# GPS layer on one core: seven expert tiles from the first seven token tiles, and the list of places by products of marks

### Which function is being tuned?

```python
x = x + _L0_gnn_ref(xn, edge_index, ...) + _L0_mix_ref(xn[None], ...)[0]
x = x + _L0_ffn_ref(_layernorm(x, axis=-1)[None], router_w, w1, w2)[0]
...
def _L0_ffn_ref(hidden_states, router_w, w1, w2):
    flat = hidden_states.reshape(B * S, H)
    probs = jax.nn.softmax(flat @ router_w.T, axis=-1)
    topk_probs, topk_idx = jax.lax.top_k(probs, TOP_K)          # 2 of 8
    importance = probs.sum(axis=0)
    running = 1 + (1.0 - DECAY) * (importance - 1) + EPS
    balanced = topk_probs / running[topk_idx]
    balanced = balanced / balanced.sum(axis=-1, keepdims=True)
    h = jax.nn.silu(jnp.einsum('th,eih->tei', flat, w1))        # 768 -> 256
    outs = jnp.einsum('tei,ehi->teh', h, w2)                    # 256 -> 768
    sel = jnp.take_along_axis(outs, topk_idx[:, :, None], axis=1)
    return (sel * balanced[..., None]).sum(axis=1)
```

### What does the change do?

The groups become 7 and 3 token tiles. Seven slots (`NE`) are filled from full expert tiles of the first group alone, gathered from a DRAM copy of its rows of their own (`early_d`); the other twenty take the rest once all tokens are routed, and that second routing stands on DVE and TensorE between the first expert tiles. The list of places is a sum over tokens of products of two marks (row and column), the column's mark times the token's number, accumulated in PSUM. Normalized rows stand in `x1` itself, once its own write to `out` has landed. The bias of the second attention is added with the eviction of `o2T`, the division takes one DVE instruction for five tiles, and the router's eight columns stand beside the first half of the `fin` weights (`wuo0`). In the first seven slots ACT makes the copies that DVE makes in the others. The diff, cut to its core:

```diff
         NS = 2 * NT + E - 1
         KT = NT
-        TABLE_W = (E - 1) * KT + NS
-        GROUPS = [range(6), range(6, NT)]
+        TABLE_W = E * KT
+        GA = 7
+        GROUPS = [range(GA), range(GA, NT)]
+        NE = -(-(2 * GA * P - E * (P - 1)) // P)
+        EARLY_S, LATE_S = range(NE), range(NE, NS)
+        hot_row = at("hot_row", 105472, [P, 2, GA, P])
+        hot_col = at("hot_col", 112640, [P, 2, GA, TABLE_W])
+        col_hot = at("col_hot", 117120, [P, NS - NE, TABLE_W])
...
             load_w2(0), load_w2(1)
             for g, tiles in enumerate(GROUPS):
                 sp.wait_ge(row_done, g + 1)
                 for t in tiles:
                     sp.wait_ge(y2_done, t + 1)
-                    sp.dma_start(y_d[t * P:(t + 1) * P, :], yrow[:, t, :]).then_inc(y_out, 16)
-            sp.wait_ge(sum_begun, 16 * NT)
+                    r = slice(t * P, (t + 1) * P)
+                    if g == 0:
+                        sp.dma_start(early_d[r, :], x1[:, t, :]).then_inc(y_out[0], 16)
+                for t in tiles:
+                    r = slice(t * P, (t + 1) * P)
+                    sp.dma_start(y_d[r, :], x1[:, t, :]).then_inc(y_out[1], 16)
...
-            pool.wait_ge(list_blank, 16)
...
-            for g, tiles in enumerate(GROUPS):
-                pool.wait_ge(placed, g + 1)
-                for t in tiles:
-                    for k in range(2):
-                        n = rows(t)
-                        pool.indirect_dma_start(list_d, bass.IndirectOffsetOnAxis(ap=place[0:n, k, t:t + 1], axis=0),
-                                                token_no[0:n, t:t + 1], None,
-                                                bounds_check=P * TABLE_W - 1).then_inc(listed_out, 16)
-            pool.wait_ge(listed_out, 16 * 2 * NT)
-            pool.dma_start(listed, list_d.rearrange("(p c) o -> p (c o)", c=TABLE_W)).then_inc(list_in, 16)
             pool.wait_ge(pad_out, 16)
-            pool.wait_ge(y_out, 16 * NT)
+
+            def fetch(s):
...
+                rows_d, last = (early_d, GA * P - 1) if s < NE else (y_d, T + P - 1)
+                pool.indirect_dma_start(xs[s % XS][:, :], None, rows_d,
+                                        bass.IndirectOffsetOnAxis(ap=token_ix[:, s:s + 1], axis=0),
+                                        bounds_check=last).then_inc(xs_in[s % XS], 16)
+
+            pool.wait_ge(y_out[0], 16 * GA)
             pool.wait_ge(rows_known, 1)
-
-            def fetch(s):
...
             for s in range(NS):
                 if s + XS < NS:
+                    if s + XS == NE:
+                        pool.wait_ge(y_out[1], 16 * NT)
+                        pool.wait_ge(rows_known, 2)
                     finished(pool, "xT2", s, 1)
                     pool.wait_ge(gate_done, s + 1)
                     fetch(s + XS)
+                if s == NE:
+                    pool.wait_ge(sums_known, 1)
                 evacuated(pool, "y", s, 0), evacuated(pool, "y", s, 1)
                 if s:
                     pool.wait_ge(sum_out, 16 * s)
-                pool.indirect_dma_start(out, bass.IndirectOffsetOnAxis(ap=sum_ix[:, s:s + 1], axis=0),
+                target = token_ix if s < NE else sum_ix
+                pool.indirect_dma_start(out, bass.IndirectOffsetOnAxis(ap=target[:, s:s + 1], axis=0),
                                         yout[s % YO][:, :], None, compute_op=ALU.add,
...
+                act.wait_ge(sum_begun[g], 16 * len(GROUPS[g]))
                 for t in GROUPS[g]:
-                    nc.scalar.activation(yrow[:, t, 0:D], x1[:, t, :], ACT.Identity, scale=rs2[:, t:t + 1],
+                    nc.scalar.activation(x1[:, t, 0:D], x1[:, t, 0:D], ACT.Identity, scale=rs2[:, t:t + 1],
...
-                for d in range(5):
-                    ins = nc.vector.scalar_tensor_tensor(
-                        out=o2[:, 5 * i + d, h * C2:(h + 1) * C2], in0=pv[:, d, 0:C2], scalar=rec[:, d:d + 1],
-                        in1=b2_r[:, h * C2:(h + 1) * C2], op0=ALU.mult, op1=ALU.add)
-                    step(ins) if d < 4 else ins.then_inc(free("agg2", h, i), 1)
+                nc.vector.tensor_tensor(o2[:, 5 * i:5 * (i + 1), h * C2:(h + 1) * C2], pv[:, :, 0:C2],
+                                        rec[:, :].unsqueeze(2).broadcast_to([P, 5, C2]), ALU.mult).then_inc(free("agg2", h, i), 1)
...
+            def marks(g):
+
+                n = len(GROUPS[g])
+                for k in range(2):
+                    nc.vector.tensor_tensor(hot_row[:, k, 0:n, :], from_zero.unsqueeze(1).broadcast_to([P, n, P]),
+                                            chosen[g][:, k, 0, :].unsqueeze(2).broadcast_to([P, n, P]), ALU.is_equal)
+                    for i, t in enumerate(GROUPS[g]):
+                        ins = nc.vector.tensor_scalar(hot_col[:, k, i, :], columns, chosen[g][:, k, 1, i:i + 1],
+                                                      slot_no[:, t:t + 1], ALU.is_equal, ALU.mult)
+                    ins.then_inc(hot_done, 1)
...
+                hot = col_hot[:, 0:len(slots), :]
+                step(nc.vector.tensor_tensor(hot, columns.unsqueeze(1).broadcast_to([P, len(slots), TABLE_W]),
+                                             column[:, r].unsqueeze(2).broadcast_to([P, len(slots), TABLE_W]), ALU.is_equal))
...
+            def entries(slots):
+                r, hot = slice(slots[0], slots[-1] + 1), col_hot[:, 0:len(slots), :]
+                step(nc.vector.tensor_tensor(hot, hot, listed.unsqueeze(1).broadcast_to([P, len(slots), TABLE_W]), ALU.mult))
+                step(nc.vector.tensor_reduce(out=row_f[:, r], in_=hot, op=ALU.add, axis=AX.X))
...
+            dve.wait_ge(pad_out, 16)
+            for t in GROUPS[0]:
+                residual(t)
+            inv_std_begin(mv3, span(0))
+            residual(GA)
+            shifted(0)
+            residual(GA + 1)
+            two_largest(0)
+            residual(GA + 2)
+            inv_std_begin(mv3, span(1))
+            places(0)
+            marks(0)
+            early_order()
+            b = finished(dve, "list", 0)
+            nc.vector.tensor_copy(listed, b[:, 0:TABLE_W]).then_inc(free("list", 0), 1)
+            evacuated(dve, "list", 0)
+            entries(EARLY_S)
+            nc.vector.tensor_scalar(token_ix[:, 0:NE], row_f[:, 0:NE], -1.0, None, ALU.add).then_inc(rows_known, 1)
+            shifted(1)
+            spare_places()
+            two_largest(1)
+            balances()
+            gates(0), gates(1)
+            places(1)
+            nc.vector.tensor_copy(spare, finished(dve, "spare")[:, 0:E]).then_inc(free("spare"), 1)
+            evacuated(dve, "spare")
+            marks(1)
+            gates(2), gates(3)
+            late_order()
+            b = finished(dve, "list", 1)
+            nc.vector.tensor_tensor(listed, listed, b[:, 0:TABLE_W], ALU.add).then_inc(free("list", 1), 1)
+            evacuated(dve, "list", 1)
+            entries(LATE_S)
+            r = slice(NE, NS)
+            step(nc.vector.tensor_scalar(empty[:, r], row_f[:, r], 0.0, slot_no[:, NT:NT + 1], ALU.is_equal, ALU.mult))
+            nc.vector.scalar_tensor_tensor(out=token_ix[:, r], in0=row_f[:, r], scalar=-1.0, in1=empty[:, r],
+                                           op0=ALU.add, op1=ALU.add).then_inc(rows_known, 1)
+            gates(4), gates(5)
...
-                        if hf == 0:
-                            evacuated(pe, "pre", len(PRE) - 1)
-                            for k in range(2):
-                                ins = mm(b[:, HALF:HALF + E], o2T[(t - 1) % 2][:, k, :], wuo_rw[:, k, :], k == 0, k == 1)
+                            w = wuo0[:, k, :] if hf == 0 else wuo[:, k, HALF:D]
+                            ins = mm(b[:, 0:w.shape[1]], o2T[(t - 1) % 2][:, k, :], w, k == 0, k == 1)
...
+            def listing(g):
+                b = take(pe, "list", g)
+                for k in range(2):
+                    pe.wait_ge(hot_done, 2 * g + k + 1)
+                    for i, t in enumerate(GROUPS[g]):
+                        n = rows(t)
+                        ins = mm(b[:, 0:TABLE_W], hot_row[0:n, k, i, :], hot_col[0:n, k, i, :], k == 0 and i == 0,
+                                 k == 1 and i == len(GROUPS[g]) - 1)
+                ins.then_inc(full("list", g), 1)
...
+            for t in range(NT + 1):
                 fin_step(t)
-            pe.wait_ge(numbers_done, 14)
+            pe.wait_ge(numbers_done, 12)
             ranks(0)
-            fin_step(NT)
-            ranks(1)
-            pe.wait_ge(prob_done, len(GROUPS))
-            b = take(pe, "imp")
-            for t in range(NT):
-                ins = mm(b[:, 0:E], ones[0:rows(t), :], prob[0:rows(t), t, :], t == 0, t == NT - 1)
-            ins.then_inc(full("imp"), 1)
-            pe.wait_ge(spare_found, 1)
-            b = take(pe, "spare")
-            for e in range(E):
-                ins = mm(b[:, e:e + 1], matches[:, e, :], slot_no[:, 0:1], True, True)
```

(138 more changed lines are left out.)

205 lines of the change are left out of this document (112 added, 93 removed).

### What did one profiled run look like?

One profiled execution on the slowest core, in us unless ns is written; L12 is line 12 of the kernel. 1 busy time (PEld: TensorE's weight loads), 2 busy tenths in 40 slices (PEclk: granted clock), 3 DMA queues, 4 the chain that ended last, 5 costly groups with the idle time before them and its releaser, 6 DMA issues.

```text
span 1125.7 us, 14698 instructions
## 1 busy us (share of the span) xinstructions
PE 974.6 (87%) x5256; PEld 831.3 (74%) x5256; DVE 674.3 (60%) x1681; ACT 417.4 (37%) x658; POOL 408.6 (36%) x322
## 2 busy tenths in 40 slices
PE   3999988999999977964999989997789538999993
PEld 3898657776879977964999989896666436776772
DVE  7679997205643224678988868757957554333331
ACT  2544110333320003355788856438733302222220
POOL 3168888888888750003000000000000442344341
PEclk9999997899999988995999999868989558999997
DMA  9986456322544493114000000470054432656653
GB/s 294 220 202 161 78 114 168 62 24 1 113 65 76 84 266 132 25 43 177 13 15 1 1 1 1 154 269 13 1 177 173 138 129 50 133 115 121 129 119 56
DMA packets 77379, 115.77 MB, mean 103 GB/s; under 512 B 33089, under 2 KB 51899, under 8 KB 77309
## 3 DMA queue, kind: packets, MB, share of 16 engines
q0 software_dynamic: 36048, 40.48, 21.7%
q1 hardware_dynamic: 41261, 74.36, 20.4%
HBM read 85.18 MB, written 29.63 MB: 102 GB/s over the span
## 4 chain that ended last, share of the span: by engine, by line
PE 27%; DMA 15%; DVE 11%; issue 6%; ACT 3%; POOL 2%; another core or an unknown queue 1%; POOLq 0%; DVEq 0%; ACTq 0%
PE bank L1665 15%; DMA out<-yout,sb_negq 13%; PE bank L1904 9%; DVE pbuf L1408 3%; DVE pbuf L1397 3%; DVE sb_before L1342 2%; DMA cnt<-table 2%; PE bank L1676 1%; ACT h L988 1%; PE bank L1951 1%; ACT vbuf L1002 1%; POOL cnt L684 1%; DVE o L1443 1%; PE bank L1841 1%
## 5 line engine op out<-in xcount | busy, mean ns | idle before, releaser
L668 POOL DMA_INDIRECT table<-match_n,slot_ix x168 | 279.5, 1664 | 91.6 <-issue 47.2
L1904 PE MATMUL bank<-h,pbuf 128*128 128x193 f32 (+1 forms) x1200 | 189.8, 320 | 19.5 <-DVE pbuf L1408 18.9
L1904 PEld LDWEIGHTS bank<-h,pbuf 128*128 128x128 f32 x1200 | 182.9, 198 | 26.3 <-DVE pbuf L1408 23.7
L724 POOL DMA_INDIRECT list_d<-sb_wk,sb_negq x20 | 19.9, 993 | 331.9 <-DVE sb_negq L1561 326.4
L1342 DVE CUSTOM_DVE_ANT_0 sb_before<-a_row,pen 128x1280 bf16<-128x1280 f32 x60 | 89.4, 1491 | 18.7 <-ACT pen L945 12.5
L1206 DVE SCALAR_TENSOR_TENSOR junk_k<-keyrow,key,sb_before 128x384 uint8<-128x384 f32 x168 | 92.9, 615 | 9.1 <-DMA keyrow<-key_d 8.0
L1665 PE MATMUL bank<-xnT_hi,w_hi 128*128 128x512 f32 (+1 forms) x216 | 86.2, 399 | 10.6 <-issue 7.0
L1011 ACT ACTIVATE pbuf<-pbuf 128x1280 f32<-128x1280 f32 x60 | 76.7, 1278 | 42.4 <-DVE pbuf L1397 42.4
L1408 DVE SCALAR_TENSOR_TENSOR pbuf<-pbuf,cnt 128x1280 f32<-128x1280 f32 x60 | 88.8, 1487 | 0.0
L1665 PE MATMUL bank<-w_hi,xnT_hi 128*128 128x384 f32 x240 | 83.1, 346 | 0.0
L1665 PE MATMUL bank<-w_hi,xnT_lo 128*128 128x384 f32 x240 | 81.4, 339 | 0.0
(11 more groups left out here) (330 smaller groups left out, 1876.3 us busy)
## 6 DMA issues: line engine op xcount, KB each, us to landing
keyrow<-key_d SPq DMA_DIRECT2D x28, 384.0 KB
cnt<-table POOLq DMA_DIRECT2D x20, 320.0 KB, 8.9
w_all<-in_w1T SPq DMA_DIRECT2D x8, 768.0 KB
w_all<-in_w2T SPq DMA_DIRECT2D x8, 768.0 KB
u_row<-m_d POOLq DMA_DIRECT2D x8, 640.0 KB, 6.4
w_raw<-in_kqvT SPq DMA_DIRECT2D x4, 1152.0 KB, 16.9
y_d<-yrow SPq DMA_DIRECT2D x10, 388.0 KB
acc_d<-ubuf SPq DMA_DIRECT2D x20, 192.0 KB, 2.8
```

The source lines that it names most:

```text
L668: pool.indirect_dma_start(table[i], bass.IndirectOffsetOnAxis(ap=slot_ix[:, g:g + 1], axis=0), match_n[:, g:g + 1], None, compute_op=ALU.a ...
L724: pool.indirect_dma_start(list_d, bass.IndirectOffsetOnAxis(ap=place[0:n, k, t:t + 1], axis=0), token_no[0:n, t:t + 1], None, bounds_check ...
L1904: ins = nc.tensor.matmul(b[:, d * stride:d * stride + chans + 1], score[:, dt * P:(dt + 1) * P], h_t[:, st, h, 0:chans + 1], start=st == 0 ...
```

### How fast was the old version?

| | |
|---|---|
| median of 3 runs | 1131.01 us |
| profiled execution, its own time | 1127.45 us |
| its span | 1125.7 us |
| mean granted TensorE clock | 0.905 |
| PE busy | 974.6 us (87%) |
| DVE busy | 674.3 us (60%) |
| ACT busy | 417.4 us (37%) |
| POOL busy | 408.6 us (36%) |

### What did the forecast say?

The prediction took the kernel to end on a serial chain of 27 expert tile additions, with TensorE nearly as limiting. A first gather 32 us earlier, less 4 us before the first addition, gave 1131 - 28 = 1103 us, range 1094 to 1115.

### Did it help?

Change in run time: -3.5%.

The changed kernel takes 1090.21 us (median of 4 runs, 1085.66 to 1094.71), the kernel before, run beside it, 1131.63 us: ratio 0.9648, interval 0.9611 to 0.9685.

The account below looks back on a forecast made before the run.

Parts of the forecast that it names:

- The loop can't be shortened, only started sooner: Closing chain of 27 expert tile additions: the change keeps all tiles and products, so only its start moves earlier.
- The period given, 6.25 us: Closing chain of expert tiles: 26 periods between first and last addition take 162.6 us, 6.25 us each.
- The second routing's 30 us of DVE hide behind the early tiles: Late places on DVE during the first expert tiles: some 30 us of work, hidden.
- The first gather starts 32 us sooner: GpSimd's first gather of expert rows: issued near 890 us instead of 922.21 us, 32 us earlier.
- the end of the seventh token tile's residual at 860: Last projection: with the router product merged into the wide one, the seventh tile's residual should end near 860 us.
- the choices at 872: First routing: the choices of seven token tiles finish at 872 us, against 875.9 us for six before.
- the part of the shorter products: Last projection on TensorE: merging the narrow router product into the wide one removes 0.51 us a token tile.
- 4 us more from gather to first addition: First gather to first addition: 24.5 us before, plus 4 us for shared transfers, spare places and ranking on TensorE.
- a loop starved to 7.5 us a tile: Expert tile loop: late routing and doubled row writes cost 34 us, giving 1137 us; slower by over 1%: 0.04.

### Why was the prediction right in its direction and too small?

The main cause of the measured 41.4 us (1131.63 to 1090.21, ratio 0.9648, 0.9611 to 0.9685) is that seven expert tiles no longer wait for the second routing: with this split alone undone the kernel takes 1112.39 us, so the split is 22.2 us (20 to 24 by other ways to compare the same runs). The second part is the cheaper last projection, which alone takes the kernel before from 1129.84 to 1117.48 us, 12.4 us. What is left, some 5 to 7 us, is the marks, the groups of seven and three tiles, and ACT's copies together; they were not tried one by one.

- "The loop can't be shortened, only started sooner": right. From first to last addition of the 27 expert tiles 168.8 us before and 168.75 after; 168.8 to 172.5 in seven profiles, without an order that follows the edits. The period given, 6.25 us, was wrong for a miscounted issue: 168.8 us are 26 periods of 6.49.
- "The second routing's 30 us of DVE hide behind the early tiles": right, with 3.4 us to spare. The late indices were written at 925.34 us, and the first gather that uses them was issued at 928.76 without a wait.
- "The first gather starts 32 us sooner", the first term that failed. The sum put the end of the seventh token tile's residual at 860, the choices at 872 and the gather at 890 us of the profile before, and had no entry for the cheaper divisions. The changed kernel's profile reads 858.5, 871.0 and 890.1, which looks like a hit and is none: this execution was 6.2 us late before it came to any of it, by chance (the unchanged kernel, profiled a second time, was 7.3 us late at the same point). Less these 6.2 us they are 852.2, 864.8 and 883.8. Counted from the begin of the second attention, which lies ahead of all edits on the path, the first gather moved from 157.3 to 119.0 us, by 38.4: 6.4 us more than forecast, or 4.7 against the second profile of the kernel before (155.7). The seventh residual alone holds 7.8 us of it; behind it the path is longer than forecast, as the gather waited 1.35 us with its indices ready for the early rows' write to DRAM.
- The missing entry is measured: the kernel before with the cheap division alone has its first residual 8.6 us sooner (67.6 us after the begin of the second attention, 76.2 in both profiles of before) and its sixth 11.3. Of the 8.6 us, 4.0 are work: four divisions of 0.9 us for 2.0. 1.3 are a wait that the edit relaxes, since the first transposes wait for the divisions of their own five tiles only. The other 3.3 us, and all 2.7 behind them, go with TensorE's clock. Before, it stood idle for 3.13 us ahead of the last projection and then ran 6 us at a granted 0.51; with the cheap division it kept 1.00, and the first four products of the last projection took 1.56 us instead of 2.93. I counted the part of the shorter products (0.51 us a token tile, where 3.25 us became 2.83, 0.42) and none of this. Nor do the reasons given add up to the 860: before, the residual ended at 866.6 us, and seven times 0.51 less is 863. So 3 us without a source hid part of the missing 11.3.
- "4 us more from gather to first addition", the second term that failed: wrong in sign. The distance went from 24.5 to 22.9 us, so 5.6 us of the miss are here. The reasons given for the 4 us held: the second copy of the rows delays the landing of the first gather by 2.6 us (6.7 us, 4.1 with the copy written later), and spare places and the second ranking take TensorE 2.6 us (905.04 to 907.64) ahead of the first result. What the sum lacked is the gain against them: before, TensorE waited 3.5 us for a copy that DVE made after its long extraction, and ran the first 24 products in 7.97 us at a granted 0.72 (7.07 us in the second profile); after, ACT makes the copy and they take 5.79 us. With the split undone, where neither the second copy of the rows nor the second ranking stands between, the distance is 18.4 us, 6.1 less than before.
- That the marks bring an earlier gather by themselves is not shown. With the split undone, the kernel that has them starts its first gather after 144.4 us; the kernel before with the cheaper last projection, which keeps the indexed writes, after 141.5. But the latter also has other groups, and its first gather waits for the rows of three slots, not of all. What the marks cost against indexed writes inside the split was not tried.

6.4 us, 5.6 us and 1 us after the last addition make the 13 us of the miss, by the first profile of the kernel before; by the second they are 4.7, 4.6 and 1.3, and the loop 3.5, so the parts are good to 1 to 3 us each. The rival of the prediction, a loop starved to 7.5 us a tile, didn't come: TensorE was busy for 60.00 of 60 us in it.

### What carries over to other kernels?

When a chain of equal steps ends the kernel, price a change by the start of the chain, and give the first steps the data of the part that is ready first; then compare the time at which the late data are known with the step that first needs them (here 3.4 us of margin). Count predicted times from an event that the change doesn't touch, since one profile may lie 6 or 7 us off at that point by chance. And look at what a shortened wait of TensorE does to its granted clock afterwards: here the clock was worth some 6 us, the shorter work 4.

### What did the runs show of the hardware?

An idle time of TensorE of 3.13 us between two busy stretches was followed by 6 us at a granted 0.51 in the second profile of the kernel before, and one of 3.14 us by 0.50 in the first; with idle times of about 0.5 us at the same place it stayed at 1.00 in the kernel with the cheap division. Some 20 us earlier, idle times of 2.39 and 1.8 us around 20 products were followed by 7 us at 0.71 and 0.69 in the same two profiles, and two idle times of 1.31 us, with the cheap division, by 1.00. A gather of 128 rows landed within 6.7 us while the hardware queue was writing 388 KB copies, and within 4.1 us without them (4.0 in the kernel before, 3.9 with the split undone). By the Trainium skill, "DMA: Bandwidth & Descriptors", section on queues, rings and completion order, each DMA engine goes round the queue rows that have work, packet by packet; the longer landing agrees with it. One DVE instruction of 128x480 with a broadcast factor took 0.66 us where five of 128x96 took 1.73.
